# Weight sums on TensorE, a rearranged start, and a third weight layout in a Winograd-like convolution with softmax mixing

### Which function is being tuned?

```python
x = x + conv_mix(group_norm(x, 32 groups))          # x: 8 x 64 x 48 x 48, fp32
def conv_mix(x, coupler_w, coupler_b, weight, bias):
    sel = softmax(conv1x1(x, coupler_w) + coupler_b, axis=1)   # 8 sets per pixel
    sel = sel / sel.sum(axis=1)
    conv = conv3x3(x, w, pad=1)                     # 8 sets x 64 channels out, 64 in
    conv = conv + bias                              # the bias is shared by the sets
    return einsum('bschw,bshw->bchw', conv, sel)    # weighted sum over the sets
```

### What does the change do?

TensorE sums the kernel's three columns by products with a unit matrix (`eye_mat`), into PSUM banks that are not yet in use; VectorE's sums are gone. The second point is the first less twice the middle column. The host lays out a third copy of part of the weights, `weight_mix`, with the first kernel row in the lower 64 lanes and the second in the upper 64, so one instruction makes both rows' tails of the last points. VectorE makes one of the input's first heads; the orders on VectorE, ScalarE and TensorE are changed; two transfers of the first fill are issued by ScalarE; the load of the next two images and that of the residual stand earlier; the warm-up matmuls are fewer.

```diff
-W_TAILS_OF_POINT = ((3, 3), (5, 5), (7, 8), (9, 10))
+W_TAILS_OF_POINT = ((3, 3), (5, 5), (8, 8), (9, 9))
-WARM_SMALL = (28, 30)
-WARM_WIDE = 10
+WARM_SMALL = 28
+WARM_WIDE = 6
...
+        w_pt1 = [pair[2][:, 0, :], pair[2][:, 1, :], pair[1][:, 1, :]]
...
             for r in range(K):
                 sp.dma_start(w_raw[:, r, :, :].rearrange("p b n -> p (b n)"), weight[:, r, :]).then_inc(w_loaded[r], 16)
+            sp.dma_start(w_mix[:, :, :].rearrange("p b n -> p (b n)"), weight_mix).then_inc(w_mix_loaded, 16)
             first_fill(0, 0)
+            load_res(0, 0)
             first_fill(1, 0)
             first_fill(0, 1)
-            load_res(0, 0)
             first_fill(1, 1)
...
             group_sums(0)
-            warm_small(WARM_SMALL[1])
+            def kernel_point1(r, columns):
+
+                for kx in columns:
+                    last = nc.tensor.matmul(w_pt1[r], eye_mat[:, :], w_raw[:, r, kx, :], start=kx == 0, stop=kx == 1)
+                return last
+
+            pe.wait_ge(w_loaded[0], 16)
+            kernel_point1(0, (0, 2, 1)).then_inc(w_point1, 1)
+            pe.wait_ge(w_loaded[1], 16)
+            kernel_point1(1, (0, 2, 1)).then_inc(w_point1, 1)
+            pe.wait_ge(w_loaded[2], 16)
+            kernel_point1(2, (0,))
             pe.wait_ge(bounds_set, 2)
             pe.wait_ge(w_chain, 2)
             nc.tensor.matmul(w_bank[:, 0:2], ones[:, :], tiny[:, :], start=True, stop=False)
             nc.tensor.matmul(w_bank[:, 0:2], ones[:, :], w_max[:, :], start=False, stop=True).then_inc(w_added, 1)
+            kernel_point1(2, (2, 1)).then_inc(w_point1, 1)
...
-            for i in range(2):
+            for i in range(3):
                 first_point(i, 0, 0, i == 0)
+            for i in range(3):
+                first_point(i, 1, 0, i == 0)
             pe.wait_ge(c_tails, 1)
-            pe.wait_ge(h_done, 1)
             pe.wait_ge(h_first, 2)
             pe.wait_ge(t_first, 2)
             logits(0)
-            for i in range(2):
-                first_point(i, 1, 0, i == 0)
-            first_points(2, 0)
             round_(0, True, True)
...
+            def fill_beside():
+
+                pts, cols = slice(0, 2), slice(0, PW + FIRST_PAIRS)
+                act.wait_ge(h_first, 2)
+                act.dma_start(op[0][0:C, 1, pts, cols], v_head[0:C, pts, cols]).then_inc(first_in[0], 16)
+                act.dma_start(op_two[0][C:P, :, cols],
+                              v_head[0:C, 1, cols].unsqueeze(1).to_broadcast([C, 2, PW + FIRST_PAIRS])).then_inc(first_in[0], 16)
+
             bound_of(0)
             first_heads(1, 0)
             bound_of(1)
             bound_of(2)
-            first_heads(0, 0)
+            fill_beside()
+            act.wait_ge(scale_ready, 1)
+            for k in range(2, NP):
+                edge(0, k)
+            first_heads(2, 0)
             act.wait_ge(w_chain, W_STEPS)
-            w_heads_of(0, slice(0, 1))
-            w_heads_of(0, slice(1, 2))
-            w_heads_of(0, slice(2, 3))
+            for r in range(K):
+                w_heads_of(0, slice(r, r + 1))
+            load_ahead(1)
+            first_heads(3, 0)
+            w_heads_of(1)
             first_heads(1, 1)
             first_heads(0, 1)
-            first_heads(2, 0)
-            w_heads_of(1)
-            first_heads(3, 0)
+            act.wait_ge(w_mix_loaded, 16)
+            act.activation(w_mix_head[:, :, :], w_mix[:, :, :], ACT.Copy, scale=scale[:, 0:1]).then_inc(w_mix_heads, 1)
             w_heads_of(2)
...
-            exponentials(0, 0)
             copy_m1(1, 0)
             first_heads(2, 1)
+            exponentials(0, 0)
             first_heads(3, 1)
-            load_ahead(1)
...
+            def kernel_point2(r):
+
+                dve.wait_ge(w_point1, r + 1)
+                if r == 2:
+                    dve.wait_ge(w_heads[0], K)
+                dve.scalar_tensor_tensor(w_pt2[:, r, :], w_raw[:, r, 1, :], -2.0, w_pt1[r], ALU.mult, ALU.add) \
+                    .then_inc(w_point2, 1)
+
+            def mixed_tails():
+
+                dve.wait_ge(w_mix_heads, 1)
+                dve.scalar_tensor_tensor(w_tail[:, 2:NP, 0, :], w_mix[:, :, :], scale[:, 0:1], w_mix_head[:, :, :],
+                                         ALU.mult, ALU.subtract).then_inc(w_tails, 1)
+
+            def last_row_tail(k):
...
+            def first_head():
+
+                dve.wait_ge(v_first[0], 1)
+                dve.wait_ge(h_first, 1)
+                dve.tensor_scalar(v_head[:, 0, PW:PW + FIRST_PAIRS], v_pts[:, 0, 0:FIRST_PAIRS], norm_scale[:, 0:1], None,
+                                  ALU.mult).then_inc(h_first, 1)
...
             first_input_point(0)
             input_tails_of(1, 0, 1)
-            kernel_sum(0)
-            kernel_point1(0)
+            first_head()
+            input_tails_of(0, 0, 2)
             first_input_point(1)
-            kernel_sum(1)
-            kernel_point1(1)
             weight_bound()
+            kernel_point2(0)
             scales()
-            input_tails_of(0, 0, 2)
-            kernel_sum(2)
-            kernel_point1(2)
+            kernel_point2(1)
+            first_point_tail(0)
+            first_point_tail(1)
+            kernel_point2(2)
+            first_point_tail(2)
+            input_tails_of(2, 0, 3)
+            input_tails_of(3, 0, 4)
+            second_point_tails()
             coupler_parts()
-            first_point_tails()
-            kernel_point2()
             input_tails_of(1, 1, 1)
             input_tails_of(0, 1, 2)
-            input_tails_of(2, 0, 3)
-            second_point_tails()
-            input_tails_of(3, 0, 4)
+            mixed_tails()
+            last_row_tail(2)
+            seed(0, 0)
             with_bias(0, 0)
             maximum(0, 0)
             less_maximum(0, 0)
-            last_point_tails(2, 0)
-            last_point_tails(2, 1)
-            seed(0, 0)
+            last_row_tail(3)
             add_up(0, 0)
-            last_point_tails(3, 0)
             invert(0, 0)
-            last_point_tails(3, 1)
             divide(0, 0)
...
             inverse_deviation(0)
-            pool.wait_ge(w_heads[0], 1)
             for k in range(2, NP):
                 raw_point(k, LOADS - 1)
...
+    weight_mix = np.concatenate([taps[:, 0, 0:K:2, :], taps[:, 1, 0:K:2, :]], axis=0).reshape(P, 2 * N)
```

More of the change, by code:

```diff
@@ L80, with program @@
 LOAD_AT = 14
-def program(nc, x, x_pix, weight, bias, coupler_w, coupler_b, matrices, out):
+def program(nc, x, x_pix, weight, weight_mix, bias, coupler_w, coupler_b, matrices, out):
     with ExitStack() as ctx:
@@ L92, in program @@
         w_raw = sb("w_raw", [P, K, K, N])
-        w_sum = sb("w_sum", [P, K, N])
-        w_pts = sb("w_pts", [P, 2, K, N])
+        w_junk = sb("w_junk", [P, K, N])
+        w_mix = sb("w_mix", [P, 2, N])
+        w_mix_head = sb("w_mix_head", [P, 2, N], F16)
+        w_pt2 = sb("w_pt2", [P, K, N])
         w_head = sb("w_head", [P, NP, K, N], F16)
@@ L113, in program @@
         bias_all = sb("bias_all", [P, C])
-        mats = sb("mats", [P, 2, P])
-        mean_mat, diff_mat = (mats[:, k, :] for k in range(2))
+        mats = sb("mats", [P, 3, P])
+        mean_mat, diff_mat, eye_mat = (mats[:, k, :] for k in range(3))
         minus_half = sb("minus_half", [P, 1])
@@ L178, in program @@
         w_added = sem("w_added")
-        w_sums = sem("w_sums")
         w_point1 = sem("w_point1")
@@ L184, in program @@
         w_minus = sem("w_minus")
+        w_mix_loaded = sem("w_mix_loaded")
+        w_mix_heads = sem("w_mix_heads")
         c_heads = sem("c_heads")
@@ L299, in first_fill @@
                 sp.dma_start(op[0][0:C, 0, pts, cols], heads[:, :, cols]).then_inc(landed, 16)
-                sp.dma_start(op[0][0:C, 1, pts, cols], heads[:, :, cols]).then_inc(fifth, 16)
+                if g or part:
+                    sp.dma_start(op[0][0:C, 1, pts, cols], heads[:, :, cols]).then_inc(fifth, 16)
                 sp.dma_start(op[0][C:P, 1, pts, below], heads[:, :, above]).then_inc(landed, 16)
-                if g == 0:
+                if g == 0 and part == 0:
+                    pass
+                elif g == 0:
                     sp.dma_start(op_two[0][C:P, :, cols], v_head[0:C, 1, cols].unsqueeze(1).to_broadcast([C, 2, width])) \
@@ L452, in _ @@
             pe.wait_ge(ready, 1)
-            warm_small(WARM_SMALL[0])
+            warm_small(WARM_SMALL)
             pe.wait_ge(mats_loaded, 16)
             group_sums(0)
-            warm_small(WARM_SMALL[1])
+            def kernel_point1(r, columns):
[8 more added lines that the diff above has]
+            kernel_point1(2, (0,))
             pe.wait_ge(bounds_set, 2)
@@ L522, in first_heads @@
                 act.wait_ge(v_first[k], ((1, 2), (2, 3), (2, 3), (2, 3))[k][part])
-                if k >= 2 and part == 0:
-                    edge(0, k)
+                if k >= 2:
                     act.wait_ge(edge_done, k - 1)
```

(33 more changed lines are left out.)

### What does the profiler show before the change?

The page is one execution under the profiler, slowest core; times in us unless marked ns, Lnnn a source line. Parts: engine busy times, 40 slices in busy tenths (PEclk is TensorE's granted clock), DMA queues, the critical chain, the costliest instruction groups (busy, mean ns, idle before and its releaser), DMA issues.

```text
span 344.2 us, 5508 instructions
## 1 busy us (share of the span) xinstructions
PE 325.8 (95%) x1730; PEld 157.3 (46%) x1730; DVE 282.4 (82%) x508; ACT 108.9 (32%) x159; POOL 229.9 (67%) x329
## 2 busy tenths in 40 slices
PE   8959599999999899999999999999999899999993
PEld 8924244444544344444544344444544344444441
DVE  2789999997799697877799688887799687777786
ACT  1758262155411152164411152164411111111110
POOL 3420288899995489899874489899863499433343
PEclk9987999999999999999999999999999999999998
DMA  6543989507980298008980297009830496001002
GB/s 215 218 89 82 268 211 213 126 0 195 215 222 2 73 239 182 1 0 212 186 235 1 81 231 179 0 0 234 178 80 0 112 237 146 0 24 46 1 1 69
DMA packets 30230, 41.34 MB, mean 120 GB/s; under 512 B 2112, under 2 KB 23232, under 8 KB 29824
## 3 DMA queue, kind: packets, MB, share of 16 engines
q1 hardware_dynamic: 29328, 37.49, 45.9%
q10 hardware_dynamic: 880, 3.58, 3.4%
HBM read 11.97 MB, written 4.72 MB: 48 GB/s over the span
## 4 chain that ended last, share of the span: by engine, by line
PE 72%; DVE 23%; issue 4%; DVEq 1%; POOL 0%; POOLq 0%
PE pair L390 41%; PE pair L402 14%; PE pair L398 10%; PE w_bank L450 5%; DVE high L792 4%; DVE pair L791 3%; DVE half L800 3%; DVE pair L777 2%; DVE pair L775 2%; PE side L380 1%; DVE v_tail L977 1%; DVE w_tail L948 1%; DVE w_tail L917 1%; DVE w_tail L924 1%; DVE mix L759 0%
## 5 line engine op out<-in xcount | busy, mean ns | idle before, releaser
L390 PE MATMUL pair<-w_head,op 128*128 128x512 f16 x864 | 234.7, 381 | 9.0 <-DVE half L800 4.9
L390 PEld LDWEIGHTS pair<-w_head,op 128*128 128x128 f16 x864 | 83.4, 98 | 113.0 <-DVE half L800 9.5
L402 PE MATMUL pair<-w_tail,op 128*128 128x512 f16 x288 | 109.7, 381 | 0.5 <-DVE w_tail L951 0.5
L577 ACT ACTIVATE m_sb<-pair 128x512 f32<-128x512 f32 x72 | 42.9, 596 | 202.4 <-PE pair L402 194.0
L1106 POOL TENSOR_TENSOR quarter<-half 128x256 f32<-128x256 f32 x71 | 52.7, 742 | 64.6 <-DVE half L800 63.9
L791 DVE TENSOR_TENSOR pair<-pair,sel_now 128x512 f32<-128x512 f32 x71 | 49.4, 696 | 39.0 <-PE pair L402 38.9
L800 DVE TENSOR_TENSOR half<-pair,high 128x512 f32<-128x512 f32 x71 | 49.1, 692 | 9.5
L398 PE MATMUL pair<-w_tail,op_two 128*128 128x512 f16 x144 | 54.6, 379 | 0.1
L775 DVE TENSOR_TENSOR pair<-pair,m_sb 128x512 f32<-128x512 f32 x72 | 49.6, 689 | 0.0
L777 DVE TENSOR_TENSOR pair<-m_sb,pair 128x512 f32<-128x512 f32 x72 | 49.3, 684 | 0.0
L792 DVE TENSOR_TENSOR high<-pair,sel_now 128x512 f32<-128x512 f32 x71 | 48.3, 680 | 0.0
(11 more groups left out here) (107 smaller groups left out, 192.3 us busy)
## 6 DMA issues: line engine op xcount, KB each, us to landing
op<-v_head SPq DMA_DIRECT2D x14, 600.0 KB, 8.2
x_res<-x_pix SPq DMA_DIRECT2D x8, 576.0 KB, 6.5
op_two<-v_head SPq DMA_DIRECT2D x14, 300.0 KB, 9.2
op<-v_tail SPq DMA_DIRECT2D x14, 300.0 KB, 6.2
op<-v_head SPq DMA_DIRECT2D x14, 288.0 KB, 8.5
out<-y_out SPq DMA_DIRECT2D x7, 576.0 KB, 3.9
x_raw<-x ACTq DMA_DIRECT2D x3, 1152.0 KB, 9.7
w_raw<-weight SPq DMA_DIRECT2D x3, 768.0 KB, 8.5
```

The costliest lines, as they stand in the source:

```text
L390: nc.tensor.matmul(dst, op[b][:, 0, j, at + r * PW:at + r * PW + P], w_head[:, j, r, :], start=fresh and r == 0, stop=False, skip_group_ch ...
L402: return nc.tensor.matmul(dst, op[b][:, 1, j, at:at + P], w_tail[:, j, 0, :], start=False, stop=True, skip_group_check=True)
L577: act.activation(m1_sb[:, i % LOOK, :], pair[i % SETS_OF_BANKS][:, 0, :], ACT.Copy).then_inc(m1_copied, 1)
```

### How long did it take before?

| | before |
|---|---|
| time, median of 3 | 346.08 us (345.93 to 346.24) |
| profiled execution: its own time | 345.96 us |
| profiled execution: its span | 344.2 us |
| TensorE busy | 325.8 us (95%) |
| VectorE busy | 282.4 us (82%) |
| GpSimd busy | 229.9 us (67%) |
| ScalarE busy | 108.9 us (32%) |
| 24 to 40 us: TensorE, VectorE, ScalarE busy | 12.15, 15.68, 10.22 us of 16 |
| 24 to 40 us: granted TensorE clock | 0.79 |

### Faster or slower?

New time over old: 0.9869, so faster.

| | before | after |
|---|---|---|
| time, median of 4 runs each | 346.16 us (345.93 to 346.37) | 341.60 us (341.33 to 342.03) |
| profiled execution: its own time, its span | 345.96, 344.2 us | 341.60, 339.8 us |
| first weighted product on VectorE | 41.05 us | 36.52 us |
| 24 to 40 us: VectorE busy, of 16 us | 15.68 us | 14.78 us |
| 24 to 40 us: granted TensorE clock | 0.79 | 0.89 |

The ratio is 0.9869, with a 95% interval of 0.9852 to 0.9887: 4.6 us faster. The first weighted product comes 4.53 us earlier, and the profiled execution is 4.36 us shorter. What follows that product is as long as before within 0.2 us: the profiled time less the start of the product is 304.9 us before and 305.1 us after.

What follows compares the result with a forecast made beforehand. VectorE was taken to bound the start until 41.05 us: 4.7 and 1.27 us saved, 1.25 us added, net 4.7 us less; with some 0.4 us of waits, gain 4.3 us, predicted 341.8 us, range 340.4 to 343.8 us.

Steps and rivals of the forecast that it cites:

- the start is VectorE's and counts one for one: VectorE, 12.7 to 41.05 us: nearly gapless, so whatever it loses before 41 us moves the whole rest one for one.
- The sums taken off VectorE: VectorE before the first weighted product: three kernel sums and three first-point sums go, 4.7 us less.
- The collision itself: VectorE's six sums: one stretched to 1.18 us where the other five take about 0.70 us, counted within the 4.7 us.
- The tails of the last points: VectorE: 1.27 + 0.75 us for each of two points become one pass of 1.27 and two of 0.75, 1.27 us less.
- What was added: VectorE: normalised input head about 0.75 us, second point in three PSUM-read pieces 2.25 in place of 1.75 us; 1.25 us more.
- The waits: VectorE, for ScalarE's three first heads made between about 18.8 and 20.9 us: some 0.4 us in all.
- TensorE's sums: TensorE: nine fp32 products of 512 columns, 0.91 us each; scale's sum answered near 18.0 us, last row ready near 19.8 us.
- The step that failed: Fill of the last points: no term in the sum, only a risk if it landed past 41 us.
- the half of the first points' fill that ScalarE issues: ScalarE's queue: starts after 16.6 us, but VectorE needs its operands only at the seed near 31 us, so lateness has slack.
- the danger that was named: Earlier loads delay the last points' fill past 41 us and TensorE's clock falls: about 348 us; slower overall had chance 0.07.

### Why was the prediction right?

The kernel became 4.6 us faster (346.16 to 341.60 us, forecast 341.8) because VectorE, which sets the pace of the start, had less to do before its first weighted product: that product moved from 41.05 to 36.52 us, and the rest of the program stayed as long as it was. Point by point:

- That the start is VectorE's and counts one for one: shown. In eleven of the twelve kernels that were measured the profiled time less the start of the first product lies between 304.9 and 305.2 us. The twelfth is the kernel before with the third weight layout alone, where GpSimd got the residual too late.
- That the savings, not the new order, make the gain: shown. With the six sums alone put back on VectorE the kernel took 344.62 us, with the old tails alone 342.87 us, and with both undone, so that only the order and the early transfers were left, 346.60 us, no faster than the kernel before.
- The sums taken off VectorE, forecast at 4.7 us with one of them stretched by a collision: 4.48 us in the trace before, start to start, and 3.99 us where they were put back, without a collision.
- The collision itself was counted among the savings, but it moved. GpSimd's last two pieces had stretched a sum by 0.5 us and a small operation by 0.5 us; after the change they stretch the first two input operations by 0.8 us in all. With these two pieces held back as before, the two operations took 0.82 and 0.81 us again.
- The tails of the last points, forecast at 1.27 us by summing durations: too small. With the third layout alone added to the kernel before, the first product came 1.60 us earlier, and with the old tails put back into the changed kernel VectorE needed 2.1 us more. Each change between the lower and the upper 64 lanes costs 0.1 us beyond the durations, and the old tails in the new order also wait 0.35 us for the exponentials. The Trainium skill, page "VectorE: DVE Perf Modes", section "Two Vector instructions with no wait between them", says that an instruction whose operands start in another group of 32 lanes than those before it waits for all earlier ones to finish; the starts 0.03 us after the end, where others overlap by 0.07, agree.
- What was added, forecast at 1.25 us: 0.54 us for the normalised input head and about 0.3 us for the second point in three pieces. Both are cheaper than thought.
- The waits, forecast as 0.4 us of new ones: VectorE waited 0.17 us for the scale's sum and 0.17 us for the first weight head. The prediction left out that the kernel before had waited 0.76 us for the scale's sum, so the waits came out as a saving of 0.4 us.
- TensorE's sums, forecast at 0.91 us a product: 0.90 us, and the scale's sum was answered at 18.07 us, forecast 18.0. The Trainium skill, page "FP8 and Floating Point Precision", section "TensorE Precision Notes", has four passes for a true fp32 product; 0.90 us against 0.22 us for the fp16 product of 512 columns agrees.
- The step that failed: the fill of the last points. The prediction gave slack to the half of the first points' fill that ScalarE issues, and that held: VectorE's first seed started at 30.08 us without a wait. For the fill of the last points its sum had no term; it saw a danger only if that fill landed past 41 us. It landed at 32.3 us, 7.1 us after its last issue, TensorE then ran at 1.2 GHz after its idling, and VectorE waited 0.74 us for it. This is the danger that was named (the loads moved up run against this fill, and the clock falls), in a small form and with a landing nine microseconds sooner. With the next images' load put back behind that fill, its last transfer took 3.3 us, the wait was gone and the kernel took 340.78 us; with the load left early and TensorE kept busy over the gap, 340.89 us.

So the mechanism was right, and that the total came out within 0.2 us of the forecast is partly luck, since errors offset each other: VectorE would have stood at 35.78 us without the new wait, 1.0 us better than forecast, and the wait gave 0.74 us of that back. The pieces account for the move: 4.48, 1.60, 0.53 (the small operation, no longer stretched) and 0.42 us (waits) saved, 0.54, 0.27, 0.80 (the two operations now stretched) and 0.19 us (a later first operation) spent, make 5.2 us of the 5.27 us from 41.05 to 35.78 us.

What stays open: in the kernel before with the third layout alone the residual took 13.7 us from its issue at 36.9 us to GpSimd's start, against 11.3 us before from 36.3 us. Which of the transfers beside it (the fills, the images) costs it those 2.4 us was not tried alone. The single times of that kernel, from 345.5 to 348.7 us, suggest that it varies from run to run. Open too is what decides whether TensorE's clock falls in a gap: 2.86 us of idling left it high in one kernel, 2.84 us brought it down in another.

### What carries over to other kernels?

Find the first event that the rest of the program follows at a fixed distance (here the first weighted product, 305.1 us ahead of the end) and price a change by that event alone. A saving on the engine that leads up to it is kept only if everything that meets it there, transfers above all, is early enough: the third layout alone moved the first product up by 1.6 us, and the kernel was still no faster (347.10 us against 346.33 us), because the residual arrived late. A load that nobody needs soon should not be issued beside a fill that the critical engine waits for.

### What did the runs show of the hardware?

- GpSimd and VectorE: beside GpSimd operations on SBUF, VectorE operations whose inputs all lie in SBUF took 1.08 and 1.35 us in place of 0.82 and 0.81; with GpSimd's pieces moved beside operations that read one operand from PSUM, nothing was stretched. GpSimd paid as well: its two pieces took 2.37 and 2.09 us beside stretched operations and 1.57 us beside the others. A sum with both inputs in SBUF that began 0.2 us ahead of GpSimd's piece, in the kernel before, kept its 0.69 us. The Trainium skill, page "SBUF — State Buffer", section "Who interferes with whom", says that a VectorE instruction with two SBUF inputs contends with a GpSimd instruction that reads SBUF, and one with at most one SBUF input does not, unless it runs in a mode that uses both ports. The stretched rows with two SBUF inputs and the rows with one input in PSUM agree; the scaled copy `cw_pts`, with one tensor input, was stretched too (0.77 us, 0.24 us otherwise), and no run shows whether it ran in such a mode.
- Input heads: the fp32 to fp16 copy with a scale took 0.51 us for 576 columns on VectorE and 0.77 us on ScalarE.
- Transfers: one and the same fill of the second image took SyncE 0.60 us to issue at 43.48 us in the changed kernel and 2.88 us at 43.37 us with the images' load put back late. An issue that takes so long also delays those behind it. What decides the length of the issue was not tried.
